# Three attention layers and a graph layer on one core: the last layer's m projection with nodes on partitions, and attention weights in two homes

## The chip, the core and the metric

The kernel runs on one core of one Trainium2 chip. The metric is the device time in microseconds (us) of one execution. Before the change it is 2632.8 us, the median of 3 runs (2630.99 to 2633.24).

## The reference, cut to what matters

128 graphs of 128 nodes with 256 features in float32 go through four layers, each `x = layernorm(x + layer(x))`. Layers 0 to 2 are masked attention with 4 heads of 64. Layer 3 is a graph layer with 8 heads of 32:

```python
m = embs @ map_w.T + map_b
sem = m.reshape(b, s, h, dk).transpose(0, 2, 1, 3)
norm = jnp.maximum(jnp.linalg.norm(sem, axis=-1, keepdims=True), COS_EPS)
n = sem / norm
cos = jnp.einsum('bhsd,bhtd->bhst', n, n)
cos = cos * (~sm).astype(cos.dtype)
cos_adj = (cos > THRESHOLD).astype(embs.dtype)
q = (m @ q_w.T + q_b).reshape(b, s, h, dk).transpose(0, 2, 1, 3)
k = (m @ k_w.T + k_b).reshape(b, s, h, dk).transpose(0, 2, 1, 3)
...
adj = cos_adj * p_attn
...
Ax = jnp.einsum('hbst,hbtd->hbsd', adj_h, sem_h)
AxW = Ax @ gcn_W.T
denom = adj_h.sum(-1, keepdims=True) + 1.0
out = jax.nn.relu(AxW / denom)
```

The step that matters is n: every node's m is cut into 8 heads of 32 numbers, and each head is divided by its own length. So 16 lengths belong to one node of a pair of graphs (2 graphs, 8 heads).

## The kernel before, in words

Two graphs make a tile; tiles alternate between two streams, s = 0 and 1, each with its own four PSUM banks (`psum[s][:, bank, :]`, 128 x 512 float32 each). A layer is 32 iterations (NT) of two blocks, one for each stream, so there are 192 attention blocks and 64 graph blocks. All five queues (TensorE, VectorE, ScalarE, GpSimd, SyncE) are written out by hand with semaphores: each engine executes its list in order, and a wait holds up all that stands behind it on that engine. FREED and FULL in the code are offsets into those semaphores' counts. In a block, `now`, `nxt` and `ending` are three tiles at different ages: while stream s finishes tile `now` and starts tile `nxt`, the other stream's tile `ending` is in the middle.

Projections are exact to float32 by splitting each operand in a high part of reduced type (F32R) and a low rest: `split_product` makes hi·hi, hi·lo and lo·hi, so one projection is 12 matmuls of 128 x 256. Weights lie split in `w_part` (attention) and `g_part` (graph layer), 4 matrices each.

At a change of attention layer VectorE splits the next layer's weights into the same `w_part`: `split_qkv` does Q, K and V at once (a copy and a subtraction of 128 x 1536, lines 1149 to 1162) after the last use of the old ones, `split_out` does the fourth one block pair later.

The graph layer's block in the order of TensorE (`graph`, lines 738 to 766) is: transposed gates of `now`; the new tile's x transposed; pairs of `ending`, half 0 (masks, scores and cosines); the second gates; `gated_values`; the m projection of `nxt` (`graph_project_m`); `transpose_out`; the k projection; the gates of `ending`; `square_sums`; pairs of `ending`, half 1; the q projection and the values' projection of `nxt`.

m comes out of `project_t` with features on partitions: bank 3 holds 2 x 128 features by 256 nodes. ScalarE adds the bias and squares it (`m_square`, line 934), adds the bias and copies it (`m_out`, 926). `square_sums` (line 665) multiplies the squares by `head_ones`, a block-diagonal matrix of ones, which both sums over a head's 32 partitions and spreads the sum over them: one matmul of 128 x 512 in plain float32. ScalarE turns the 128 x 512 sums into inverse norms by Ln and Exp (956, 958), and VectorE multiplies m by them in SBUF (`normalised`, 1188). The pairs of half 0 wait for that (`n_ready`).

Where a wait is mentioned below, "the chain of n" is this one from the m projection to the operand of the cosines.

## Time and profile before

| | |
|---|---|
| median of 3 runs | 2632.8 us |
| the profiled execution's own time | 2630.27 us |
| its span, first to last instruction | 2628.5 us |
| TensorE's mean granted clock | 0.999 of 2.4 GHz |
| TensorE busy | 2604.5 us (99%) |
| its weight loads, beside the matmuls | 2374.4 us (90%) |
| VectorE busy | 2082.0 us (79%) |
| ScalarE busy | 2103.5 us (80%) |
| GpSimd busy | 1032.4 us (39%) |
| DMA engines | 21.3% of 16 engines' span |

"Busy" is the time in which at least one instruction of the engine was under way. Matmuls are pipelined, so the durations of single ones overlap; what one costs is read from the starts of neighbours in the timeline, and so it is done below. An "x2" at the end of a matmul row counts records: a plain float32 matmul leaves two records, an F32R one leaves one.

### The profile page before, as it was taken

The page shows a single profiled execution, that of the slowest core. Times are in us where ns is not written, and L with a number is a line of the kernel's source. Part 1 is how long each engine was busy: PE and PEld are TensorE (multiplying, and loading weights), DVE is VectorE, ACT ScalarE, POOL GpSimd, SP SyncE. Part 2 cuts the span into 40 slices and gives each one's busy share as a digit, 9 for nine tenths or more (in the row PEclk, how much of TensorE's full clock was granted, in tenths as well). Part 3 has the DMA queues.
Part 4 walks back from the last instruction along what each step waited for, and adds up shares of the span by engine and source line. Part 5 has one row for each costly group of instructions (what it writes and reads, how often), then busy time and mean ns, then how long its engine had stood idle before and what let it go on. Part 6 is the DMA issues. An engine that isn't in the chain of part 4 may idle for free. (4 is left out here: it accounts for less than half of the span.)

```text
span 2628.5 us, 93314 instructions
## 1 busy us (share of the span) xinstructions
PE 2604.5 (99%) x31970; PEld 2374.4 (90%) x31970; DVE 2082.0 (79%) x6048; ACT 2103.5 (80%) x7749; POOL 1032.4 (39%) x1545
## 2 busy tenths in 40 slices
PE   9999999999999999999999999999999999999998
PEld 8999999999999999999999999988888888888887
DVE  6777787887777777788777777778888888888887
ACT  6777777777777777777777777788888888888887
POOL 3454545454444444454545454412222222122122
PEclk9999999999999999999999999999999999999999
DMA  2222222222222222222221222111121121221221
GB/s 83 68 59 68 59 68 59 68 62 80 63 64 63 66 61 67 60 82 68 60 68 60 68 61 66 59 56 58 54 62 54 58 62 51 61 62 50 62 62 42
DMA packets 231569, 164.72 MB, mean 63 GB/s; under 512 B 79344, under 2 KB 231536, under 8 KB 231536
## 3 DMA queue, kind: packets, MB, share of 16 engines
q1 hardware_dynamic: 231536, 164.31, 21.3%
q8 instruction: 17, 0.28, 0.0%
q14 instruction: 16, 0.13, 0.0%
HBM read 97.14 MB, written 67.11 MB: 62 GB/s over the span
## 5 line engine op out<-in xcount | busy, mean ns | idle before, releaser
L879 ACT ACTIVATE probs_all<-probs_all,neg_max 128x128 f32<-128x128 f32 x1536 | 596.1, 390 | 2.6 <-DVE neg_max L1088 2.1
L386 POOL TENSOR_TENSOR probs_all<-probs_all,rcp 128x512 f32<-128x512 f32 x192 | 200.0, 1042 | 698.6 <-DVE rcp L1094 698.6
L970 ACT ACTIVATE probs_all<-psum,neg_max 128x128 f32<-128x128 f32 x1024 | 367.2, 393 | 56.9 <-DVE neg_max L1201 56.9
L410 POOL TENSOR_SCALAR x_new<-y_sum,neg_mean,rstd 128x256 f32<-128x256 f32 x510 | 283.8, 564 | 140.3 <-ACT rstd L902 130.1
L1102 DVE COPY probs_t_all<-psum 128x512 f32<-128x512 f32 x192 | 132.9, 692 | 257.5 <-PE psum L523 257.3
L893 ACT ACTIVATE ot_hi<-psum 128x512 fp32r<-128x512 f32 x192 | 114.7, 597 | 272.0 <-PE psum L590 272.0
L491 PE MATMUL psum<-xt_hi,w_hi 128*128 128x256 f32 x1536 | 328.0, 295 | 2.1 <-DVE w_lo L1155 1.5
L491 PE MATMUL psum<-xt_lo,w_hi 128*128 128x256 f32 x1536 | 308.7, 283 | 0.0
L491 PE MATMUL psum<-xt_hi,w_lo 128*128 128x256 f32 x1536 | 307.4, 282 | 0.0
L1211 DVE SCALAR_TENSOR_TENSOR probs_all<-psum,probs_all 128x128 f32<-128x128 f32 x1024 | 246.9, 288 | 72.8 <-ACT probs_all L970 72.7
L879 ACT ACTIVATION_READ_ACCUMULATOR probs_all<-probs_all,neg_max 128x1 f32 x1536 | 288.2, 188 | 0.0
L1088 DVE TENSOR_REDUCE neg_max<-probs_all 128x4 f32<-128x512 f32 x384 | 263.7, 687 | 13.3
L491 PEld LDWEIGHTS psum<-xt_hi,w_hi 128*128 128x128 f32 x1536 | 234.2, 189 | 35.1 <-issue 35.1
L1082 DVE TENSOR_TENSOR probs_all<-psum,mask_add 128x512 f32<-128x512 f32 x384 | 261.5, 681 | 0.4 <-PE psum L566 0.4
L393 POOL TENSOR_TENSOR x_keep<-stage,bias_rows 128x512 f32<-128x512 f32 x192 | 248.2, 1293 | 3.2 <-DMA bias_rows<-in_attn_bo 1.8
L970 ACT ACTIVATION_READ_ACCUMULATOR probs_all<-psum,neg_max 128x1 f32 x1024 | 237.9, 232 | 0.0
L491 PEld LDWEIGHTS psum<-xt_hi,w_lo 128*128 128x128 f32 x1536 | 236.7, 189 | 0.0
L491 PEld LDWEIGHTS psum<-xt_lo,w_hi 128*128 128x128 f32 x1536 | 236.4, 189 | 0.0
L456 POOL TENSOR_SCALAR keep<-mask_words 128x2 f32<-128x2 uint8 x64 | 12.3, 193 | 537.9 <-DVE total L1235 537.9
L590 PE MATMUL psum<-probs_t_all,v_rows 128*64 128x128 f32 x3072 | 210.1, 279 | 3.8 <-DVE probs_t_all L1102 3.8
L566 PE MATMUL psum<-kt,qt 64*128 64x128 f32 x3072 | 213.6, 279 | 0.0
L1120 DVE BATCH_NORM_STATS2 bn<-y_sum 128x6 f32<-128x256 f32 x512 | 187.0, 408 | 27.6 <-POOL y_sum L446 27.5
(120 smaller groups left out, 7212.3 us busy)
## 6 DMA issues: line engine op xcount, KB each, us to landing
x_mid<-x_new SPq DMA_DIRECT2D x192, 256.0 KB, 2.1
stage<-x_mid SPq DMA_DIRECT2D x192, 256.0 KB, 2.7
stage<-in_x SPq DMA_DIRECT2D x64, 256.0 KB, 2.7
x_keep<-x_mid SPq DMA_DIRECT2D x64, 256.0 KB, 2.9
out<-x_new SPq DMA_DIRECT2D x64, 256.0 KB, 2.1
mask_words<-in_adj SPq DMA_DIRECT2D x256, 32.0 KB, 2.3
raw_w<-in_attn_w SPq DMA_DIRECT2D x2, 1024.0 KB, 5.9
raw_w<-in_gcn_w SPq DMA_DIRECT2D x1, 1024.0 KB, 6.0
```

The source lines that it names most:

```text
L386: pool.tensor_tensor(probs[s][:, 0], probs[s][:, 0], rcp[s][:, 0:H].unsqueeze(2).to_broadcast([P, H, N]), ALU.mult).then_inc(probs_ready[0 ...
L393: pool.tensor_tensor(x_keep[s][:].rearrange("p (b f) -> p b f", b=GB), stage[s][:], bias_rows[:].unsqueeze(1).to_broadcast([P, GB, D]), AL ...
L410: last = pool.tensor_scalar(x_new[s][:, b * D:(b + 1) * D], y_sum[s][:, b * D:(b + 1) * D], neg_mean[s][:, b:b + 1], rstd[s][:, b:b + 1], ...
L491: last = pe.matmul(dst, left[a](c), right[b](c), start=(k == 0), stop=(k == n - 1))
L566: last = pe.matmul(psum[s][:, SC0 + r, o:o + N], qt[s][rows, c, b * N:(b + 1) * N], kt[s][rows, c, b * N:(b + 1) * N], start=True, stop=True)
L590: last = pe.matmul(psum[s][r * DH:(r + 1) * DH, WK0, o:o + N], v_rows[s][:, v:v + DH], probs_t[s][:, r, c * GB + b, :], start=True, stop=True)
L879: last = act.activation(probs[s][:, b, h, :], probs[s][:, b, h, :], ACT.Exp, bias=neg_max[s][:, b * H + h:b * H + h + 1], accum_out=row_su ...
L970: last = act.activation(probs[s][:, p, i, :], psum[s][:, 2 * p + q, b * N:(b + 1) * N], ACT.Exp, bias=neg_max[s][:, p * 4 + i:p * 4 + i + ...
L1082: dve.tensor_tensor(probs_all[:, s, b * GF:(b + 1) * GF].rearrange("p (c f) -> p c f", c=DC), psum[s][:, SC0 + b, :].rearrange("p (c f) -> ...
L1088: dve.tensor_reduce(neg_max[s][:, b * H:(b + 1) * H], probs[s][:, b], AX_X, ALU.max, negate=True).then_inc(max_ready[b][s], 1)
L1120: last = dve.bn_stats(bn[s][:, b, :], y_sum[s][:, b * D:(b + 1) * D])
L1211: last = dve.scalar_tensor_tensor(probs[s][:, p, i, :], psum[s][:, 2 * p + q, o:o + N], THRESHOLD, probs[s][:, p, i, :], ALU.is_gt, ALU.mu ...
```

## The change

Part one, the last layer. `graph_project_m` now calls `project_rows`, so m comes out with nodes on partitions, bank 3 holding 128 nodes by 2 x 256 features, the same 12 matmuls. As the bias now runs along the free dimension, one matmul ahead of them (`pick` by `mb_part`, 128 x 512, F32R) puts it into the bank, and the 12 add to it. ScalarE squares the bank in one instruction, VectorE sums each 32 neighbours (`head_squares`, 128 x 512 to 128 x 16), ScalarE's Ln and Exp handle 128 x 16, VectorE multiplies the bank by the 16 inverse norms (`normalised`), TensorE transposes the result in 8 transposes of 64 rows (`transpose_m`) and ScalarE copies it (`m_out`). `square_sums` is gone. The order on the engines around it is changed as shown.

Part two, the weights. Layer 0 has its weights in `w_part`, layer 1 in `g_part`, layer 2 in `w_part`; each matrix is split apart in `split_ahead`, in the four blocks ahead of a layer's last four. The layer loops of TensorE and VectorE are written out (two bodies where there was a loop of two).

Part three, what goes with it: four DMAs that load the bias of m row by row, with the elements of 4 bytes apart, in `load_graph_weights`; memsets at the start; waits moved at the entry of the last layer.

```diff
-            def square_sums(t, s):
+            def transpose_m(t, s):
 
                 pe.wait_ge(scaled_ready[s], t + FREED)
-                pe.wait_ge(sq_ready[s], t + FULL)
-                pe.matmul(psum[s][:, 2, :], head_ones[:], flat["sq"][s], start=True, stop=True).then_inc(ss_psum[s], 1)
+                pe.wait_ge(k_ready[s], ATTN_ITS + t + FULL)
+                pe.wait_ge(n_ready[s], t + FULL)
+                pe.sem_inc(x_seen[s], 1)
+                for b in range(GB):
+                    for c in range(DC):
+                        for a in range(2):
+                            last = transpose_half(s, 1, c * GB + b, n_rows[s][:, b, c * P:(c + 1) * P], a)
+                last.then_inc(mt_psum[s], 1)
...
-                project_t(s, 3, WM, g_part).then_inc(m_psum[s], 1)
+                pe.matmul(psum[s][:, 3, :], pick[:], mb_part[:], start=True, stop=True)
+                project_rows(s, 3, xt[s], WM, g_part, True).then_inc(m_psum[s], 1)
...
             def graph(now, nxt, led=False):
                 for s, other, ending in ((0, 1, now), (1, 0, nxt)):
-                    if now is not None:
-                        transpose_gates(now, s, 1, 0)
-                    if nxt is not None:
+                    if nxt is not None:
+                        if led and s == 1:
+                            pe.wait_ge(y_ready[1], ATTN_ITS + FREED)
                         if not (led and s == 0):
                             graph_transpose_x(nxt, s)
+                    if now is not None:
+                        transpose_gates(now, s, 1, 0)
                     if ending is not None:
                         graph_pairs(ending, other, 0)
...
                     if nxt is not None:
+                        if led and s == 0:
+                            pe.wait_ge(mb_ready, 1)
                         graph_project_m(nxt, s)
-                    if now is not None:
-                        transpose_out(now, s)
-                    if nxt is not None:
                         graph_project_k(nxt, s)
                     if ending is not None:
                         transpose_gates(ending, other, 0, 0)
                         transpose_gates(ending, other, 0, 1)
-                    if nxt is not None:
-                        square_sums(nxt, s)
+                    if now is not None:
+                        transpose_out(now, s)
                     if ending is not None:
                         graph_pairs(ending, other, 1)
                     if nxt is not None:
+                        if led and s == 0:
+                            pe.wait_ge(fused_ready, 5)
+                        transpose_m(nxt, s)
                         graph_project_q(nxt, s)
                         graph_values(nxt, s)
...
             def m_out(t, s):
                 act.wait_ge(g_pair_psum[s], t * 2 + FREED)
+                act.wait_ge(mt_psum[s], t + FULL)
+                act.activation(halves(flat["m"][s]),
+                               psum[s][:, 1:3, 0:GB * P].rearrange("p a (g i) -> p a g i", i=HP), ACT.Copy) \
+                   .then_inc(m_ready[s], 1)
+
+            def m_square(t, s):
+                act.wait_ge(ss_ready[s], t + FREED)
                 act.wait_ge(m_psum[s], t + FULL)
...
+                act.activation(square[s][:], psum[s][:, 3, :], ACT.Square).then_inc(sq_ready[s], 1)
...
+                act.activation(log_sq[s][:], head_sq[s][:], ACT.Ln, bias=floor_col[:, 0:1]).then_inc(ss_log_ready[s], 1)
                 act.wait_ge(ss_log_ready[s], t + FULL)
-                act.activation(flat["sq"][s], flat["sq"][s], ACT.Exp, scale=-0.5).then_inc(inv_norm_ready[s], 1)
+                act.activation(inv_norm[s][:], log_sq[s][:], ACT.Exp, scale=-0.5).then_inc(inv_norm_ready[s], 1)
...
+            def split_ahead(layer, slot, done):
 
                 dve.wait_ge(raw_loaded, layer * 16 + 16)
-                for s in range(STREAMS):
-                    dve.wait_ge(v_psum[s], layer * NT + FREED)
-                split_weights(slice(WQ, WO), layer * 2 + 3, w_split)
-
...
+                if layer > 1:
+                    for s in range(STREAMS):
+                        dve.wait_ge(wo_psum[s], (layer - 1) * NT + FREED)
+                split_weights(slice(slot, slot + 1), layer * 4 + slot + 1, done, layer_part[layer])
...
+            def head_squares(t, s):
+                dve.wait_ge(inv_norm_ready[s], t + FREED)
+                dve.wait_ge(sq_ready[s], t + FULL)
+                dve.tensor_reduce(head_sq[s][:], square[s][:].rearrange("p (h d) -> p h d", d=DK), AX_X, ALU.add) \
+                   .then_inc(ss_ready[s], 1)
+
             def normalised(t, s):
+                dve.wait_ge(mt_psum[s], t + FREED)
                 dve.wait_ge(inv_norm_ready[s], t + FULL)
-                dve.scalar_tensor_tensor(flat["m"][s], flat["sq"][s], INV_NORM_MAX, flat["m"][s], ALU.min, ALU.mult) \
+                dve.scalar_tensor_tensor(n_rows[s][:].rearrange("p b (h d) -> p (b h) d", d=DK),
+                                         inv_norm[s][:].unsqueeze(2).to_broadcast([P, GB * GH, DK]), INV_NORM_MAX,
+                                         psum[s][:, 3, :].rearrange("p (h d) -> p h d", d=DK), ALU.min, ALU.mult) \
                    .then_inc(n_ready[s], 1)
...
                 sp.dma_start(cols[:], gcn_cols).then_inc(graph_raw_loaded, 16)
+                sp.wait_ge(mb_cleared, 1)
+                for r in (0, HP):
+                    for b in range(GB):
+                        sp.dma_start(mb_raw[r:r + 1, b * D:(b + 1) * D].rearrange("o (c p) -> o c p", p=P),
+                                     gcn_cols[:, 0, :].rearrange("p c -> c p").unsqueeze(0), allow_slow_non_contiguous=True).then_inc(mb_loaded, 16)
                 sp.wait_ge(const_ready, 9)
```

TensorE's list in a graph block, from the gates of `ending` to the cosines of half 1. First before (line 523: transposes of 64 rows; 665: `square_sums`; 682: masks; 690: scores and cosines):

```order
L523 MATMUL psum<-ident,probs_all 128x64 [waits gate1_ready1]
L523 MATMUL psum<-ident,probs_all 128x64 x7
L664 REGISTER_ALU [waits scaled_ready0]
L665 MATMUL psum<-square,head_ones 128x512 [waits sq_ready0]
L682 MATMUL psum<-mask_add,ident_bf 128x256 x2
L682 MATMUL psum<-mask_add,ident_bf 128x256 [waits gt0_ready1]
L682 MATMUL psum<-mask_add,ident_bf 128x256 [waits gt1_ready1]
L690 MATMUL psum<-kt,qt 128x128 x8
L690 MATMUL psum<-m_rows 128x128 x8
```

And the same place in the changed kernel (540: transposes of 64 rows; 750: `transpose_out`; 699: masks; 705: scores and cosines):

```order
L540 MATMUL psum<-ident,probs_all 128x64 [waits gate1_ready1]
L540 MATMUL psum<-ident,probs_all 128x64 x7
L750 MATMUL psum<-ident,out_t 128x128 [waits out_t_ready0]
L750 MATMUL psum<-ident,out_t 128x128 x3
L699 MATMUL psum<-mask_add,ident_bf 128x256 x2
L699 MATMUL psum<-mask_add,ident_bf 128x256 [waits gt0_ready1]
L699 MATMUL psum<-mask_add,ident_bf 128x256 [waits gt1_ready1]
L705 MATMUL psum<-kt,qt 128x128 x8
L705 MATMUL psum<-m_rows 128x128 x8
L678 REGISTER_ALU [waits k_ready0,scaled_ready0]
L540 MATMUL psum<-ident,n_rows 128x64 [waits n_ready0]
L540 MATMUL psum<-ident,n_rows 128x64 x7
```

`square_sums` is gone, `transpose_out` has moved to its place from between the m and k projections, and the transposes of n stand behind the cosines, with waits for n and for k.

VectorE's list at the end of the first of the two graph blocks, before (1211: gates; 1244: `output_rows`; 1219: `gt0`; 1120: statistics; 1201: maxima):

```order
L1211 SCALAR_TENSOR_TENSOR probs_all,gate_sum<-psum,probs_all 128x128
L1242 REGISTER_ALU
L1244 SCALAR_TENSOR_TENSOR probs_all<-psum,total 128x512 [waits out_rows_psum0,scale_step0]
L1219 COPY probs_t_all<-psum 128x8x64 [waits gt0_psum1]
L1120 BN_STATS bn<-y_sum 128x6 [waits y_ready0]
L1120 BN_STATS bn<-y_sum 128x6
L1125 BN_AGGR mean_var<-bn 128x2 [waits bn_ready0,ones_ready]
L1125 BN_AGGR mean_var<-bn 128x2
L1201 TENSOR_REDUCE neg_max<-psum 128x4 [waits g_pair_psum1,exp0_ready1]
```

And in the changed kernel (1234: gates; 1203: `head_squares`; 1242: `gt0`; 1267: `output_rows`; 1209: `normalised`; 1224: maxima; 1135: statistics):

```order
L1234 SCALAR_TENSOR_TENSOR probs_all,gate_sum<-psum,probs_all 128x128
L1202 REGISTER_ALU [waits inv_norm_ready0]
L1203 TENSOR_REDUCE head_sq<-square 128x16 [waits sq_ready0]
L1242 COPY probs_t_all<-psum 128x8x64 [waits gt0_psum1]
L1265 REGISTER_ALU
L1267 SCALAR_TENSOR_TENSOR probs_all<-psum,total 128x512 [waits out_rows_psum0,scale_step0]
L1209 SCALAR_TENSOR_TENSOR n_rows<-inv_norm,psum 128x512 [waits inv_norm_ready0,mt_psum0]
L1224 TENSOR_REDUCE neg_max<-psum 128x4 [waits g_pair_psum1,exp0_ready1]
L1135 BN_STATS bn<-y_sum 128x6 [waits y_ready0]
```

The sum of squares stands ahead of `gt0`, `output_rows` behind it, `normalised` ahead of the maxima, and the statistics behind the first maxima.

## Rows read from the trace of the kernel before

**Rows 1.** a stretch of 30 us: PE, PEld, DVE, ACT, POOL busy, PEclk, DMA

```profile
2040.00:2070.00 30.00, 29.98 (x416) 24.92 (x408) 24.76 (x102) 25.78 (x103) 6.26 (x12) 1.00 0.18 55
```

**Rows 2.** TensorE's timeline over one graph block: start us, us, line, shapes, count

```profile
2003.68 1.12 PE L665 MATMUL psum<-square,head_ones 128*128 128x512 f32 x2
2004.65 0.60 PE L682 MATMUL psum<-mask_add,ident_bf 128*128 128x256 bf16 x4
2005.18 0.73 PE L690 MATMUL psum<-kt,qt 32*128 32x128 f32 x16
...
2006.28 0.50 PE L491 MATMUL psum<-xt_hi,g_hi 128*128 128x256 f32 x2
2006.62 0.40 PE L491 MATMUL psum<-xt_lo,g_hi 128*128 128x256 f32 x2
2006.86 0.40 PE L491 MATMUL psum<-xt_hi,g_lo 128*128 128x256 f32 x2
...
2015.13 0.64 PE L735 MATMUL psum<-ident,out_t 128*128 128x128 f32 x4
2015.52 0.48 PE L491 MATMUL psum<-xt_hi,g_hi 128*128 128x256 f32 x2
2015.84 0.39 PE L491 MATMUL psum<-xt_lo,g_hi 128*128 128x256 f32 x2
...
2017.11 0.71 PE L523 MATMUL psum<-ident,probs_all 64*128 64x64 f32 x16
2017.75 1.13 PE L665 MATMUL psum<-square,head_ones 128*128 128x512 f32 x2
```

**Rows 3.** waits: engine and line, what it waited for: total us, times, longest

```profile
PEld psum L707 <- DVE probs_all L1211: 8.9, 36, 1.0
```

**Rows 4.** ScalarE's timeline in the graph stage

```profile
2010.62 0.35 ACT L899 ACTIVATE log_var<-mean_var,eps_col 128x2 f32<-128x2 f32 x1
2011.00 0.20 ACT L902 ACTIVATE rstd<-log_var 128x2 f32<-128x2 f32 x1
...
2017.89 0.60 ACT L978 ACTIVATE probs_t_all<-psum 128x512 f32<-128x512 f32 x1
2018.38 0.83 ACT L950 ACTIVATE kt<-psum,fused_b 128x256 f32<-128x256 f32 x2
```

**Rows 5.** VectorE's timeline in the graph stage

```profile
2012.08 0.68 DVE L1201 TENSOR_REDUCE neg_max<-psum 128x4 f32<-128x512 f32 x1
2012.68 0.68 DVE L1067 TENSOR_TENSOR xt_lo<-psum,xt_hi 128x512 fp32r<-128x512 f32 x1
...
2017.86 0.69 DVE L1219 COPY probs_t_all<-psum 128x512 f32<-128x512 f32 x1 [0.26 <-PE psum L523]
```

**Rows 6.** VectorE's timeline where layer 0 ends

```profile
563.94 0.96 DVE L1153 CAST w_hi<-raw_w 128x1536 fp32r<-128x1536 f32 x1 [0.56 <-PE psum L491]
564.93 2.00 DVE L1155 TENSOR_TENSOR w_lo<-raw_w,w_hi 128x1536 fp32r<-128x1536 f32 x1
```

**Rows 7.** GpSimd's timeline at the same place

```profile
563.50 1.83 POOL L410 TENSOR_SCALAR x_new<-y_sum,neg_mean,rstd 128x256 f32<-128x256 f32 x2 [0.66 <-ACT rstd L902]
```

**Rows 8.** waits of TensorE: total us, times, longest

```profile
PE psum L590 <- DVE probs_t_all L1102: 3.8, 2, 1.9
PE psum L491 <- DVE y_sum L1115: 1.7, 1, 1.7
...
PE psum L523 <- DMA stage<-x_mid: 0.7, 1, 0.7
```

**Rows 9.** all engines' timeline inside layer 0

```profile
546.00 1.10 POOL L410 TENSOR_SCALAR x_new<-y_sum,neg_mean,rstd 128x256 f32<-128x256 f32 x2 [0.66 <-ACT rstd L902]
...
547.26 0.69 DVE L1102 COPY probs_t_all<-psum 128x512 f32<-128x512 f32 x1 [1.37 <-PE psum L523]
```

**Rows 10.** SyncE's queue where layer 2 begins: start us, us, issue

```profile
1156.99 2.02 SPq L315 DMA_DIRECT2D tail_w<-in_gcn_tail  x4
1159.50 0.40 SPq L256 DMA_DIRECT2D stage<-x_mid  x1
```

160 lines of the change are left out of this document (83 added, 77 removed).

## The prediction, on record before the changed kernel ran

> **What bounds the kernel now.** I read the page's busy times first: TensorE is busy 99% of the span, VectorE 79%, ScalarE 80%, GpSimd 39%. A busy TensorE can hide waits, so the stretches of 30 us come next: in the last layer TensorE has 29.98 of 30.00 at the full clock (2.4 GHz), while VectorE and ScalarE have 24.76 and 25.78 [rows 1]. Then the timeline of one graph block, read by the starts of neighbours: one `square_sums` starts at 2003.68, the next at 2017.75, so a block takes 14.07 us and has no hole that the rows show [rows 2]. The waits name only a small one: the weight loads of the transposed gates wait 8.9 us in 36 cases for VectorE's gates [rows 3]. So TensorE's own list sets the time, and a change counts by what it takes off that list, as long as no other engine comes late. There are 64 graph blocks, 32 iterations by two streams. I count 62 of them as running in the steady rhythm, leaving one at each end.
>
> **The graph block on TensorE, step by step.** Removed: `square_sums`, 2004.65 less 2003.68, 0.97 us [rows 2]. Removed too: an interruption. Behind `transpose_out` the first pair of projection products takes 0.32 us (2015.52 to 2015.84), where a pair in the middle takes 0.24 (2006.62 to 2006.86) [rows 2]; with m and k now adjacent, 0.08 goes. `transpose_out` itself (0.39) only moves. The 12 matmuls of m remain 12 of the same size.
>
> Added: the bias matmul, F32R with 512 columns. No row has this form. Its lower bound is two products of 256 columns, 0.24 us; its upper bound one record of plain float32 with 512 columns, half of 0.97, 0.49. I take 0.24, as it has the type of the 256-column products. Added: 8 transposes of 64 rows. Sixteen take 0.64 (2017.11 to 2017.75), so 8 take 0.32; and they cut in between two kinds of work. A change of kind costs up to 0.10 by the first pair behind the cosines (2006.28 to 2006.62, 0.34 against 0.24), so 0.32 to 0.42, and I take 0.37 [rows 2].
>
> The Trainium skill, TensorEngine Tiling (Array Packing), section Key Properties, says that changing the tiling mode, not just the tile, drains TensorE. This speaks against the change, which puts 64-row work between 32-row cosines and 128-row projections. The trace agrees in kind, with its 0.34 against 0.24; by the rule in full the transposes would cost 0.42, and the end would come some 3 us later.
>
> Sum of the work: -0.97 - 0.08 + 0.24 + 0.37 = -0.44 us a block (from -0.49 to -0.06 with all upper bounds).
>
> **Waits in the graph block.** One goes. Gates of half 1 now stand behind one maximum instead of two on VectorE, whose operations of 128 x 512 from PSUM start 0.60 apart (2012.08, 2012.68) though each lasts 0.68 [rows 5]. The 8.9 us of [rows 3] over 64 blocks are 0.14 each, but parts of them are hidden behind matmuls in flight; I count half, -0.07.
>
> One comes. Masks of half 1 wait for `gt0` (third mask) and `gt1` (fourth). `gt0` starts 0.75 after the 16 transposes start (2017.86 against 2017.11) and takes 0.69, so the bank is free after 1.44 [rows 2, 5]. Before, TensorE had the transposes, `square_sums` and two masks in between: 0.64 + 0.97 + 0.27 = 1.88. Now it has the transposes, `transpose_out` and two masks: 0.64 + 0.39 + 0.27 = 1.30 (two masks are half of 2004.65 to 2005.18). So 0.14 of wait is new [rows 2].
>
> Then the chain of n. Counted from the start of the 16 transposes: ScalarE's `gt1` starts at 0.78 and leaves ScalarE free at 1.27 (2018.38 less 2017.11). Ln and Exp of 128 x 16 are not in the trace; the nearest are those of 128 x 2, Ln at 2010.62 and Exp at 2011.00 for 0.20, 0.58 together [rows 4], which end at 1.85. VectorE meanwhile has `gt0` (from 0.75, 0.60 in pitch) and `output_rows` to 1.95, then `normalised`, an operation of 128 x 512 from PSUM like `gt0`, 0.69: 2.64, with some 0.1 for the semaphore 2.74. ScalarE's k copy (0.83) ends at 2.68 [rows 4, 5]. TensorE reaches the transposes of n at 0.64 + 0.39 + 1.63 + 0.14 = 2.80. So n is ready 0.06 early: no wait, but no cover. Behind it in TensorE's queue stand the q and values projections and with them the next block, so each 0.1 us that it comes late costs 62 x 0.1 = 6.2 us. I take 0, and as bounds 0 and a whole operation of VectorE, 0.6 a block.
>
> VectorE gets `head_squares`, 0.60 in pitch, and ScalarE loses more than it gets (two halves become one operation, 128 x 512 becomes 128 x 16 twice). VectorE's 24.76 of 30 are 11.6 of a block of 14.07; with 0.6 more they are 12.2 of about 13.7, still under the bound [rows 1].
>
> Block: -0.44 - 0.07 + 0.14 = -0.37 us; 62 blocks give -23 us.
>
> **The attention layers.** The split of 128 x 1536 twice holds up VectorE's `probs_t` copy, for which TensorE waits 3.8 us in two cases, 1.9 each [rows 6, 8]. Both go, -3.8. In their place are 8 splits of 128 x 512: a copy and a subtraction, a third of (0.96 + 2.00), 0.99 us, and about 1.1 with two starts. They stand in VectorE's gap of 1.37 us ahead of that same copy [rows 9], so they fit, if nothing slows them. GpSimd's `x_new` falls into the gap (546.00 against the copy at 547.26), and beside the large split `x_new` took 1.83 us instead of 1.10 [rows 7, 9]: the two engines hold each other up. `x_new` lost 0.7 there, about one small subtraction (a third of 2.00), so a split may lose 0 to 0.7 here; GpSimd works in less than half of the time, and I take 0.2, times 8 is +1.6 (0 to 5.6).
>
> The Trainium skill, SBUF — State Buffer, section Who interferes with whom, says that VectorE's copy in its two-port mode and its operations with two SBUF inputs share a port with GpSimd, which one of them holds for the whole instruction. The 1.83 against 1.10 agrees; by that rule a split that is always blocked would cost the upper 0.7.
>
> The layer loops written out repeat instructions that the other engines' lists match one for one; I count 0.
>
> **The DMAs of the bias.** SyncE issues four small DMAs in 2.02 us, and the stage load right behind them at 1159.50 is the one for which TensorE waits 0.7 [rows 8, 10]. Four more DMAs, of 256 elements each, stand ahead of it: +2.0 of issue if all of it shows, while the kernel before it is 1.9 us earlier there already. I take +1.5, from 0 to +5, as their landing is not in the trace.
>
> **The entry to the last layer.** TensorE waits 1.7 us for VectorE ahead of m [rows 8]. The new waits let m start at once, but with no other tile in flight the transposes of n wait for the whole chain, and the time comes back: 0, from -1.7 to +2. Memsets at the start fall into VectorE's idle time: 0.
>
> **Sum.** The profiled execution took 2630.3 us, 1.8 over its span: 2630.3 - 23 - 3.8 + 1.6 + 1.5 = 2606.6. The median of the runs lies 2.5 higher, so I forecast 2609.
>
> **The rivals.**
> Late n, slower: if `head_squares` is not done when `gt0` could start, because ScalarE's squaring stands behind the exps of `ending`, then `gt0`, and with it the masks and n, are late by a whole operation, 0.6 us. The block then costs -0.37 + 0.6 = +0.23, in all 62 x 0.6 = 37 us over the forecast: 2646. It decides from 0.37 us of lateness on. For it speaks the margin of 0.06; against it that ScalarE's list is shorter than before.
> Partly late: 0.25 of wait in each block, 15 us: 2624.
> More gain: the mask's wait of 0.14 hides behind matmuls in flight, and the gates' wait goes whole; -0.58 a block, 62 x 0.21 = 13 us better: 2596.
> The element-wise DMAs hold the queue: 1024 elements of 4 bytes. The stage load behind them is late not by 2 but by some 15 to 20 us, once: about 2625.
> The change doesn't do what it says: should some wait undo the transposes' overlap by rows, 8 would cost as `transpose_out`'s four twice, 0.78 instead of 0.37, which is 25 us: 2634, no gain left. I hold this for covered by the 16 that overlap.
>
> **How the numbers follow.** Forecast 0.55, more gain 0.13, partly late 0.14, DMA 0.08, late n 0.07, no overlap 0.03. Differences under 0.2%, about 5 us, can't be told from no change. Faster by more than that is below 2627.5: the forecast, more gain, nine in ten of partly late and half of the DMA case, 0.85. Slower (above 2638) is late n, 0.07. The rest, 0.08, is the same. The range, 2594 to 2627, holds the first three and a part of the DMA case, and leaves out about 2 in 10.
>
> **What would show it.** Right: the distance between two like matmuls of neighbouring graph blocks is 13.7 us; the bias matmul takes 0.24 to the next start; the third mask of half 1 starts 1.44 behind the gates' transposes; the 1.9 us waits are gone. Wrong: TensorE waits for `n_rows` by name (late n), or for the stage load for more than 5 us at the start of layer 2 (DMA), or the bias matmul takes 0.5; or the block stands at 14 us with VectorE above 90% busy.

## The result, and the profile after

The changed kernel takes 2625.57 us (median of 9 runs, 2623.05 to 2627.13), the kernel before 2632.43 in the same comparison (9 runs, 2630.41 to 2633.43). The ratio is 0.9973, with a 95% interval from 0.9964 to 0.9982: 6.9 us less, where 23 were forecast. The profiled execution took 2623.05 us, 7.2 less than the one of before. It is the fastest of its nine, so the trace below shows the changed kernel at its best.

The page of the changed kernel, its line of busy times:

```profile
PE 2591.7 (99%) x32418; PEld 2384.6 (91%) x32418; DVE 2124.8 (81%) x6127; ACT 2028.7 (77%) x7621; POOL 1028.5 (39%) x1545
```

TensorE is still the one that is always busy, so the time is in its list and in its holes. First its waits (engine and line, what it waited for: total us, times, longest), those after the first layer's start:

```profile
PE psum L540 <- DMA stage<-x_mid: 6.5, 1, 6.5
PE psum L540 <- DVE n_rows L1209: 2.8, 1, 2.8
PE psum L722 <- DVE probs_all L1234: 2.5, 2, 1.7
PE psum L750 <- ACT out_t L1005: 1.7, 1, 1.7
...
PE psum L540 <- DVE probs_all L1234: 0.9, 1, 0.9
PE psum L699 <- DVE probs_t_all L1242: 0.5, 1, 0.5
PE psum L602 <- DVE probs_t_all L1117: 0.2, 1, 0.2
```

Of [rows 8] the two waits of 1.9 us for `probs_t_all` are down to one of 0.2, and the 1.7 for `y_sum` is gone. The wait for the stage load has grown from 0.7 to 6.5 us. Where the last layer begins there is a new one of 2.8 for `n_rows`, with two short ones behind it (0.9 and 0.5), and one of 1.6 for `xt_lo`, which the kernel before had there, is gone too. Where the kernel ends, the wait for `out_t` has grown from 0.3 to 1.7 and those for the last gates from 1.1 to 2.5 in sum.

Then the place of the 6.5 us. SyncE's queue, which answers to [rows 10]:

```profile
1152.29 6.42 SPq L327 DMA_DIRECT2D mb_raw<-in_gcn_cols  x4
1158.75 2.41 SPq L331 DMA_DIRECT2D tail_w<-in_gcn_tail  x4
1161.68 0.41 SPq L267 DMA_DIRECT2D stage<-x_mid  x1
```

The four DMAs of the bias take 6.42 us to issue, 1.6 each, where those of `tail_w` take 0.6 and a stage load 0.41. Everything ahead of them in this queue is early by as much as TensorE: `raw_w` is issued at 1150.53, against 1155.22 in the kernel before. TensorE's timeline right behind:

```profile
1164.53 0.69 PE L540 MATMUL psum<-ident,stage 64*128 64x64 f32 x8 [6.47 <-DMA stage<-x_mid]
1164.98 1.09 PE L540 MATMUL psum<-ident,probs_all 64*128 64x64 f32 x16
1165.83 2.05 PE L578 MATMUL psum<-kt,qt 64*128 64x128 f32 x16
1167.82 1.63 PE L602 MATMUL psum<-probs_t_all,v_rows 128*64 128x128 f32 x16
1169.38 0.50 PE L507 MATMUL psum<-xt_hi,w_hi 128*128 128x256 f32 x2
```

and the same matmuls in the kernel before:

```profile
1163.44 0.47 PE L523 MATMUL psum<-ident,stage 64*128 64x64 f32 x8 [0.71 <-DMA stage<-x_mid]
1163.72 0.69 PE L523 MATMUL psum<-ident,probs_all 64*128 64x64 f32 x16
1164.21 1.14 PE L566 MATMUL psum<-kt,qt 64*128 64x128 f32 x16
1165.29 1.09 PE L590 MATMUL psum<-probs_t_all,v_rows 128*64 128x128 f32 x16
```

TensorE reaches this load at 1158.06 (1164.53 less 6.47), 4.7 us earlier than before (1162.73), and leaves the next three groups 3.1 us later than before: 1169.38 against 1166.31. The same `kt,qt` matmuls last 2.05 instead of 1.14. The stretch shows why (busy us of PE, PEld, DVE, ACT and POOL, then the granted clock, 1.00 being 2.4 GHz), with the entry to the last layer below it:

```profile
1140.00:1170.00 30.00, 23.53 (x274) 22.11 (x274) 17.15 (x36) 15.65 (x52) 10.91 (x15) 0.89 0.38 101
...
1710.00:1740.00 30.00, 25.86 (x313) 22.73 (x312) 17.81 (x69) 18.89 (x74) 3.03 (x9) 0.94 0.22 66
```

In both the engine stood still and then ran at 1.2 GHz, the lower of its two clocks, for a while. In the kernel before both stretches of the same bounds show 1.00.

Last a graph block in the steady part, which answers to [rows 2]:

```profile
2003.10 0.71 PE L540 MATMUL psum<-ident,probs_all 64*128 64x64 f32 x16
2003.75 0.66 PE L750 MATMUL psum<-ident,out_t 128*128 128x128 f32 x4
2004.24 0.75 PE L699 MATMUL psum<-mask_add,ident_bf 128*128 128x256 bf16 x4
2004.92 0.73 PE L705 MATMUL psum<-kt,qt 32*128 32x128 f32 x16
2005.47 0.62 PE L705 MATMUL psum<-m_rows 32*128 32x128 f32 x16
2006.06 0.46 PE L540 MATMUL psum<-ident,n_rows 64*128 64x64 f32 x8
2006.45 0.50 PE L507 MATMUL psum<-xt_hi,g_hi 128*128 128x256 f32 x2
...
2013.70 0.50 PE L665 MATMUL psum<-mb_part,pick 128*128 128x512 f32 x1
```

VectorE makes n in time for TensorE's transposes at 2006.06, and has a wait of its own ahead of `gt0`:

```profile
2003.85 0.69 DVE L1242 COPY probs_t_all<-psum 128x512 f32<-128x512 f32 x1 [0.43 <-PE psum L540]
...
2005.12 0.68 DVE L1209 SCALAR_TENSOR_TENSOR n_rows<-inv_norm,psum 128x512 f32<-128x512 f32 x1
```

The bias matmul starts at 1999.87 and again at 2013.70, 13.83 us apart, and at 2027.67, 13.97 later; before it was 14.07. Over many blocks: the 16 transposes of the third block start at 1734.21 before and 1738.84 after, those 61 blocks later at 2597.17 and 2587.17. That is 14.15 and 13.91 us a block, 0.24 less instead of 0.37.

The same marks divide the whole difference of the spans, 2621.2 less 2628.5, by place (us):

```
place                                      forecast   measured   from
to the stage load of layer 2, arriving       -2.2       -4.7     1158.06 / 1162.73
the bias DMAs and the half clock behind      +1.5       +7.7     to 1169.38 / 1166.31
entry to the last layer                       0         +1.7     L646 1700.91 / L634 1697.96, to the third block
steady graph blocks                         -23        -14.6     61 x 0.24
the end                                       0         +2.7     2587.17 to 2621.2 / 2597.17 to 2628.5
```

The five measured terms give -7.2; the spans differ by 7.3. The other 0.1 lies between the second place and the third.

### The profile page after: what moved, and what is told of

Same layout as the page of the kernel before. It is cut to its first block, busy times and chain, and to the rows that moved or that the text cites. A ratio compares the mean times of both kernels' runs of the same rounds, so it can differ in the third digit from the quotient of the medians.

```text
span 2621.2 us, 94242 instructions
## 1 busy us (share of the span) xinstructions
PE 2591.7 (99%) x32418; PEld 2384.6 (91%) x32418; DVE 2124.8 (81%) x6127; ACT 2028.7 (77%) x7621; POOL 1028.5 (39%) x1545
## 2 busy tenths in 40 slices
DMA packets 232608, 164.82 MB, mean 63 GB/s; under 512 B 80376, under 2 KB 232568, under 8 KB 232568
## 4 chain that ended last, share of the span: by engine, by line
PE 97%; ACT 1%; DVE 1%; SPq 0%; issue 0%; DMA 0%; DVEq 0%; POOL 0%; ACTq 0%; POOLq 0%
PE psum L507 57%; PE psum L540 9%; PE psum L602 7%; PE psum L578 7%; PE psum L705 5%; PE psum L740 3%; PE psum L722 3%; PE psum L699 2%; PE psum L750 1%; PE psum L665 1%; PE psum L516 1%; ACT probs_all L985 0%; SPq L327 0%; ACT probs_all L897 0%; PE psum L634 0%
## 5 line engine op out<-in xcount | busy, mean ns | idle before, releaser
L985 ACT ACTIVATE probs_all<-psum,neg_max 128x128 f32<-128x128 f32 x1024 | 361.0, 380 | 90.2 <-DVE neg_max L1224 86.0
L985 ACT ACTIVATION_READ_ACCUMULATOR probs_all<-psum,neg_max 128x1 f32 x1024 | 224.4, 219 | 0.0
L507 PE MATMUL psum<-xt_hi,w_hi 128*128 128x256 f32 x1024 | 218.4, 295 | 2.1 <-DVE w_lo L1173 1.5
L507 PE MATMUL psum<-xt_hi,g_hi 128*128 128x256 f32 x1024 | 217.6, 294 | 0.0
L507 PE MATMUL psum<-xt_lo,w_hi 128*128 128x256 f32 x1024 | 206.3, 283 | 0.0
L507 PE MATMUL psum<-xt_lo,g_hi 128*128 128x256 f32 x1024 | 205.4, 282 | 0.0
L507 PE MATMUL psum<-xt_hi,w_lo 128*128 128x256 f32 x1024 | 204.7, 281 | 0.0
L507 PE MATMUL psum<-xt_hi,g_lo 128*128 128x256 f32 x1024 | 204.4, 281 | 0.0
L1224 DVE TENSOR_REDUCE neg_max<-psum 128x4 f32<-128x512 f32 x256 | 175.2, 685 | 26.9 <-PE psum L705 26.9
```

Source lines behind the costliest of these rows:

```text
L507: last = pe.matmul(dst, left[a](c), right[b](c), start=(k == 0 and not opened), stop=(k == n - 1), skip_group_check=opened)
L985: last = act.activation(probs[s][:, p, i, :], psum[s][:, 2 * p + q, b * N:(b + 1) * N], ACT.Exp, bias=neg_max[s][:, p * 4 + i:p * 4 + i + ...
```

## The experiments

Each was run in five rounds beside the kernel before, whose median was 2632.2 to 2632.7 us. The changed kernel's 2625.57 is what the variants of it are compared with.

**The form of the bias DMAs.** A row of the bias is an input of its own; SyncE reads it four times:

```diff
-  sp.dma_start(mb_raw[r:r+1, b*D:(b+1)*D].rearrange("o (c p) -> o c p", p=P),
-               gcn_cols[:, 0, :].rearrange("p c -> c p").unsqueeze(0), ...)
+  sp.dma_start(mb_raw[r:r+1, b*D:(b+1)*D], gcn_row)
```

> The four bias DMAs of the changed kernel read 256 separate floats each; here each reads one contiguous row of 1 KB, from the same place in SyncE's list. Theory A (their element-wise form costs: 1.6 us each to issue, and TensorE's wait of 6.5 us with half clock behind it): the issue falls to 0.5 us each, the stage load behind them starts 4.4 us earlier, TensorE waits under 2.5 us for it, the matmuls behind are at full clock; 2625.6 falls by 6 to 8 us to 2617.6 to 2619.6. Rival B (any four more DMAs in this place cost the same, since each one waits for the queue): within 1.5 us of the changed kernel. Rival C (the wait goes but the time is taken back at the next boundary, by VectorE or GpSimd being late there): the wait for the stage is short and the time falls by under 3 us.

2617.66 us (2615.67 to 2624.97), ratio to before 0.9945 [0.9933, 0.9957]: 7.9 less than the changed kernel. SyncE's queue and TensorE's wait:

```profile
1152.90 1.51 SPq L327 DMA_DIRECT2D mb_raw<-in_gcn_row  x4
...
1156.65 0.41 SPq L267 DMA_DIRECT2D stage<-x_mid  x1
```

```profile
PE psum L539 <- DMA stage<-x_mid: 1.6, 1, 1.6
```

Theory A holds: 1.51 us of issue instead of 6.42, the load 5.0 us earlier, and the first projection behind it at 1163.15 instead of 1169.38. But the profiled execution is the second longest of its six (2621.19 us), only 1.9 less than that of the changed kernel. It loses most of these 6.2 us again at half clock, around the entry and at the end, from 2580 to 2610 for one:

```profile
1680.00:1710.00 30.00, 25.99 (x234) 24.00 (x233) 21.40 (x51) 17.46 (x59) 11.08 (x20) 0.94 0.19 61
...
2580.00:2610.00 30.00, 25.63 (x302) 21.58 (x305) 20.32 (x94) 17.46 (x78) 6.95 (x13) 0.90 0.09 28
```

The changed kernel's trace has 1.00 in both stretches.

**Their place.** The same element-wise DMAs, two iterations later:

```diff
+  with sp.Fori(2, 4) as t: ...
+  <the four DMAs of the bias>
+  with sp.Fori(4, NT) as t: ...
```

> The four element-wise DMAs are kept as they are, but SyncE issues them two iterations later, inside the steady part of layer 2, where each stage load is issued some 13 us before TensorE uses it. Theory A' (what costs is the place, where SyncE is already behind; 6.4 us of issue in a place with slack costs nothing): 2625.6 falls by 6 to 8 us, the same as with contiguous rows, and no wait for a stage load above 1.5 us is in the trace. Rival (the element-wise DMAs hold their queue beyond the issue, and whatever load stands behind them is late): a new wait for a stage load of 3 us or more two iterations later, and the time within 3 us of 2625.6.

2619.95 us (2619.62 to 2620.68), ratio 0.9951 [0.9938, 0.9964]: 5.6 less. The wait for the stage load at this place is 0.96 us, no other for a stage load is above 1, and the four DMAs take 4.00 us to issue there instead of 6.42. The place alone removes most of the cost. The gain is a little short of 6 to 8, and the trace shows where the rest goes: TensorE reaches the products without a reader at the end of the kernel 5.9 us earlier than in the changed kernel (2591.85 against 2597.77), and the stretch from there to the end takes 26.45 us instead of 23.43, with the same waits, at a granted clock of 0.89 from 2580 to 2610.

**The order of the last iteration.** ScalarE and VectorE take the order of before where no next tile exists:

```diff
   graph_exps(ending, other, 0, 0)
+  if now is not None and nxt is None: out_copy(now, s)
   graph_exps(ending, other, 0, 1)
...
+  if nxt is None: graph_maxima(now, s, 1, 1); gate(now, s, 1, 0)
+  else:           gate(now, s, 1, 0); graph_maxima(now, s, 1, 1)
```

> Only the last iteration differs from the changed kernel: where no next tile exists, ScalarE copies out_t between the two groups of exps of the other stream, and VectorE takes both maxima ahead of the gates, as in the kernel before. In the changed kernel the stretch from the first idle products of the end to the end of the span takes 23.43 us against 20.89 before. Theory D (the new order of ScalarE and VectorE, made for the steady blocks, lengthens the end: TensorE waits 1.73 us for out_t instead of 0.34, and 1.66 for the last gates instead of 0.30): the stretch goes back to 20.9 and the time falls by 2.5 us. Rival (the end is late because stream 1's chain starts later, by the block's new order on TensorE, so the two waits only move): under 0.8 us.

2620.08 us (2619.8 to 2621.9), ratio 0.9955 [0.9942, 0.9968]: 5.5 less, more than either theory gives. In the trace both waits are back near their size of before (1.1 in two cases and 0.3):

```profile
PE psum L722 <- DVE probs_all L1237: 1.3, 2, 1.1
...
PE psum L750 <- ACT out_t L1005: 0.3, 1, 0.3
```

and the span is 2618.1 us, 3.1 below that of the changed kernel. The stretch that theory D speaks of takes 21.06 us (2597.04 to the end) instead of 23.43, so 2.4 of the forecast 2.5 are there. The other 0.7 of the span lies ahead of it, where the kernels are the same, and the rest of the 5.5 is in runs that were not profiled. It stays open; their mean clocks are 0.997 and 0.998, those of the changed kernel mostly 0.996.

**The second part alone**, on the kernel before (two homes, eight splits ahead):

> The kernel before with only the second part of the change: attention weights in two homes, split two or three iterations ahead; the last layer is as before. Theory (the two waits of 1.9 us for the copy of probs_t go, and at layer 2 TensorE arrives at its stage load 4.7 us earlier, where it then waits more than the 0.7 us of before, since that load doesn't come earlier by itself): the time falls by 2 to 4.7 us from 2632.4, 3.8 if the load keeps up; the wait for the stage at layer 2 tells: 0.7 us or up to 3. Rival (eight small splits beside GpSimd cost what the two waits gave): within 1 us of the kernel before.

2625.89 us (2625.6 to 2627.38), ratio 0.9976 [0.9967, 0.9985]: 6.3 less than before, nearly as much as the whole change, and more than the theory's 4.7. The span is 4.5 shorter. The 11 runs have a mean clock of 0.998 to 1.000, those of the kernel before 0.997 to 0.999. Its stage load waits 1.6 us:

```profile
1159.62 0.46 PE L525 MATMUL psum<-ident,stage 64*128 64x64 f32 x8 [1.59 <-DMA stage<-x_mid]
```

**The last layer alone**, the changed kernel with the split of before:

> The changed kernel without its second part: the attention weights in one home, split at the boundary as before; the new last layer, its four element-wise DMAs and its entry and end stay. Theory J (the parts don't add, since both meet at the stage load of layer 2: TensorE's earlier arrival there is worth nothing while SyncE is late with its DMAs, so without the second part TensorE only arrives later at the same late load): against the changed kernel only the first boundary's 2.0 us is lost, and the wait for the stage falls from 6.5 to some 4 us: 2627 to 2628.5. Rival K (the parts add: the second part alone gave 6.3 us, so its removal costs these): 2631.9. By the forecast's own terms the last layer alone should have given 19 us.

2631.32 us (2628.27 to 2635.49), ratio 0.9999 [0.9989, 1.0008]: no gain that can be told from none. Theory J, with 2627 to 2628.5, fell. The wait for the stage load is not shorter:

```profile
1157.00 6.68 SPq L327 DMA_DIRECT2D mb_raw<-in_gcn_cols  x4
```

```profile
PE psum L540 <- DMA stage<-x_mid: 6.8, 1, 6.8
PE psum L607 <- DVE probs_t_all L1122: 4.1, 3, 1.9
```

SyncE begins with these DMAs at 1157.00 here and at 1152.29 in the changed kernel: it stands behind the stores of layer 1, which come later when TensorE does. So SyncE's lateness is relative to the pipeline. In the medians the parts add, as rival K says: 6.3 and 1.4 alone (the interval of the 1.4 includes zero), 6.9 together. The spans of the profiled executions don't add so well, -4.5 and +0.8 alone and -7.3 together; the one of the last layer alone has a mean clock of 0.996, the other two 0.999 and 0.998.

**The entry.** The q projection of the first tile stands ahead of the transposes of n:

```diff
   pe.wait_ge(fused_ready, 5)
+  graph_project_q(nxt, s)
   transpose_m(nxt, s)
-  graph_project_q(nxt, s)
+  if not (led and s == 0): graph_project_q(nxt, s)
```

> Only the first block of the last layer differs from the changed kernel: the q projection of its first tile, 12 matmuls or 1.4 us, which doesn't need n, stands ahead of the 8 transposes of n instead of behind them. In the changed kernel TensorE waits there 2.81 us for n_rows, and the rows show half clock from 1714.9 to 1718.2. Theory E (the chain squares, sums, Ln, Exp, product is exposed once, and the hole brings the half clock behind it): the wait falls to 1.4 us, the entry gets 1.4 us shorter, and 1.5 to 1.7 us more if the clock stays full: 2625.6 falls by 1.4 to 3.1. Rival F (the second stream's chain, for which TensorE waits 0.85 and 0.46 us later, ends last in any case): these waits grow by what the first one loses, and the time is within 0.7 us.

2623.22 us (2621.86 to 2624.44), ratio 0.9967 [0.9955, 0.9979]: 2.4 less. The wait for `n_rows` is 1.4 instead of 2.8, those of 0.8 and 0.5 behind it don't grow, and the stretch from 1710 to 1740 has the full clock. From the entry to the third block it is 35.10 us instead of 37.93: 1.4 of wait and 1.4 of half clock, which is theory E. The end takes 1.3 of these 2.8 us back, at a granted clock of 0.94 from 2580 to 2610.

**All three repairs** (rows, last iteration, entry):

> The changed kernel with three of the repairs at once: bias rows read by contiguous DMAs, the order of ScalarE and VectorE of the end as before in the last iteration, and q ahead of the transposes of n in the first block. If the three one-off costs are apart from each other, their gains add: 7.9 and 5.5 us as measured alone (of the second, 2.5 to 3.1 us by the trace) and 1.4 to 3.1 us: 2625.6 less 11.8 to 14.1, so 2611.5 to 2613.8. Rival (what is saved at one place brings half clock at another, as the run with contiguous rows showed a granted clock of 0.94 at the entry and 0.91 at the end): over 2615, with the mean clock below 0.997.

2610.96 us (2609.27 to 2611.4), ratio to before 0.9919 [0.9905, 0.9932]: 14.6 less than the changed kernel and 21.3 less than before, a little better than the 11.8 to 14.1 of the theory. No version with the right result is faster. That the forecast's 2609 comes near is luck: the steady blocks give 14.8 us here, not 23, and the boundaries 4.7, not 2.2. Its entry stretch runs at full clock (here with 28.67 us of TensorE where the changed kernel has 25.86):

```profile
1710.00:1740.00 30.00, 28.67 (x415) 24.55 (x415) 23.81 (x94) 22.28 (x95) 1.87 (x3) 1.00 0.14 40
```

**The hole filled.** The changed kernel, with 36 products without a reader in the wait for the stage load:

> The changed kernel with 36 products of 128 columns, whose results nobody reads, ahead of the wait for the late stage load of layer 2: 5.2 of the 6.5 us of the hole are filled, and the load still comes when it comes. Theory (the 6.8 us at half clock behind the hole are due to the hole): the wait that is left is 1.3 us, the granted clock of the stretch from 1140 to 1170 is 1.00 instead of 0.89, the matmuls behind take 2.9 us again instead of 4.9, and the time falls by 2 us to 2623.6. Rival (the half clock comes at a fixed place of the program or for another reason): the clock still falls there and the time stays within 0.7 us of 2625.6.

2623.87 us (2622.33 to 2627.64), ratio 0.9972 [0.9961, 0.9982]: 1.7 less than the changed kernel in the medians. The products took 8.2 us instead of the 5.2 that I counted, so the transposes start at 1166.04, 1.5 us later than in the changed kernel, and the place itself gains only 0.5 (first projection at 1168.90 instead of 1169.38), as do the spans. The stretch with its clock, and TensorE's timeline:

```profile
1140.00:1170.00 30.00, 30.00 (x350) 28.73 (x350) 16.85 (x36) 16.05 (x54) 10.92 (x15) 1.00 0.37 102
```

```profile
1157.90 8.20 PE L619 MATMUL psum<-ident 128*128 128x128 f32 x72
1166.04 0.47 PE L540 MATMUL psum<-ident,stage 64*128 64x64 f32 x8
```

The clock is 1.00 instead of 0.89, and from the first transpose to the first projection it is 2.9 us (1166.04 to 1168.90) instead of 4.85. The half clock here is the hole's doing, and costs 2.0 us of the 7.7.

**The weights of the last layer later still**, and 9 such products at the entry, both on the kernel with the three repairs:

> The kernel with the three repairs (2611.0), and all loads of the last layer's weights, with the bias rows and the four small ones of tail_w, issued two iterations later in layer 2, where stage loads have slack. Theory: the wait of 1.6 us for the stage load at the start of layer 2, which is that of SyncE's list there, goes: 1.6 us less, 2609.4. Rival (it waits for the stores of layer 1 that the load needs, not for SyncE's list): the wait stays, within 0.7 us of 2611.0.

> The same with 9 products of 128 columns whose results nobody reads, 1.3 us, in the wait for the first n, which is 1.4 us by now. Theory (the half clock at the entry comes from TensorE's hole there; with the hole filled the clock stays): the granted clock of the entry stretch is 1.00, and the time is up to 1.7 us less in runs in which it fell, with a smaller spread. Rival (with the hole at 1.4 us the clock stays full anyway, as 2611.0 at a mean clock of 0.999 suggests): no difference within 0.7 us.

2610.99 us (2609.95 to 2611.84) and 2612.15 (2611.26 to 2614.07). In the first, the wait of 1.6 us at the start of layer 2 is gone, so it was SyncE's list, as the theory says. But one of 0.9 comes where the loads now stand:

```profile
1194.29 0.46 PE L550 MATMUL psum<-ident,stage 64*128 64x64 f32 x8 [0.86 <-DMA stage<-x_mid]
```

The time did not follow, as the rival said, though for another reason. The trace also has half clock behind the entry, where the kernel with the three repairs and the same wait of 1.4 us for n has none:

```profile
1710.00:1740.00 30.00, 28.70 (x386) 24.93 (x386) 22.71 (x93) 21.15 (x89) 1.86 (x3) 0.94 0.14 39
```

With the products in that wait the clock is no better, 0.94 in this stretch and 0.94 in the one before it. So the theory fell, and so did the rival's ground that the clock stays full anyway. The products cost 1.2 us, more than its 0.7: they take 2.1 us where 1.3 was counted.

**The bias matmul left out** (the cosines are of m without its bias):

> The bias matmul is left out, so m lacks its bias in the cosines. Forecast's price: 0.24 us by its type, of the 0.34 from its start to the next (the other 0.10 is the change of kind behind the gated values, which falls to the next matmul): 64 x 0.24 = 15.4 us less, 2610.2, block 13.67. Rival (0.34 goes whole): 21.8 us less, 2603.8. Rival (the chain of n, now 0.2 us ahead of its transposes, or VectorE ends last once TensorE's list is shorter): a wait for n_rows by name in each block, and less than 8 us.

2609.7 us (2608.34 to 2613.27), ratio 0.9918 [0.9904, 0.9931]: 15.9 less, 0.25 for each of 64. The forecast's price of 0.24 holds, though from the start of this matmul to the next it is 0.30 to 0.34.

**Six and two of the q matmuls ahead of the masks of half 1:**

```diff
   transpose_out(now, s)
+  graph_project_q(nxt, s, 0)      # the first 6, or 2, of 12
   graph_pairs(ending, other, 1)
```

> In each block 6 of the 12 q matmuls (0.72 us) move from behind the cosines of half 1 to ahead of its masks. In the changed kernel the third mask waits 0.26 us for gt0, 16.8 us in 64 cases. Theory G (this wait is real time of TensorE's list, and more work between the gates' transposes and the masks hides it, at the price of one more change of kind, 0.08 to 0.10): 0.16 to 0.18 a block, 62 blocks, 10 to 11 us less: 2615 to 2616, the block at 13.74. Rival H (the 0.26 overlaps matmuls still in flight, since the four masks take 0.68 against 0.53 with no wait: real cost 0.15): 0.05 a block, 3 us less. Rival I (the cosines come 0.46 us later, the gates of half 1 with them, for whose transposes VectorE is ready 0.7 us early now): a wait for gates by name in each block, and the time no better than 2625.

> As the variant with 6 q matmuls ahead of the masks, but with 2 (0.24 us). With 6, TensorE waited in each block ahead of the transposes of x for VectorE's gates, 0.2 to 0.4 us, and the block grew by 0.5: the gates end 0.3 us ahead of these transposes in the changed kernel, not the 0.7 that I read at the transposes of the gates. Theory L (2 matmuls and one change of kind, 0.32 in all, less the 0.15 that the mask's wait costs, make everything behind 0.17 later, within the 0.3): no wait for gates, and 0.15 less 0.08: 0.07 a block, 4 us less than 2625.6. Rival M (the price of the change of kind, 0.10, and the mask's wait are about equal, and the gates are at their limit): within 2 us, or slower by up to 10.

2656.64 us (2655.45 to 2657.69), ratio 1.0095 [1.008, 1.0111], and 2628.41 (2627.51 to 2631.16), 0.9986 [0.9977, 0.9995]: 31 and 2.8 us slower than the changed kernel. TensorE with the six:

```profile
2004.72 0.63 PE L516 MATMUL psum<-ident,stage 128*128 128x128 f32 x4 [0.41 <-DVE probs_all L1238]
...
2013.18 0.66 PE L752 MATMUL psum<-ident,out_t 128*128 128x128 f32 x4
2013.59 0.48 PE L507 MATMUL psum<-xt_hi,g_hi 128*128 128x256 f32 x2
...
2014.39 0.61 PE L701 MATMUL psum<-mask_add,ident_bf 128*128 128x256 bf16 x4
2014.93 0.73 PE L707 MATMUL psum<-kt,qt 32*128 32x128 f32 x16
```

The masks' wait is gone, four take 0.54 instead of 0.68, and `transpose_out` takes 0.41 instead of 0.49. But the cosines come later, and the transposes of x, which wait for the gates of this stream, now stand there by name: 0.41 us. Over all blocks the bias matmuls are 14.40 us apart (first at 1708.6, last at 2615.8), 0.5 more. That is rival I, but the wait is at the transposes of x: I had read the gates' margin at their own transposes (0.7 us), not at these ahead of them (0.3). With two matmuls it is rival M: theory L's 4 us don't come, and the time is 2.8 us worse.

**The squares summed twice**, on the kernel with the three repairs:

> The kernel with the three repairs (2611.0), in which VectorE sums the squares of each tile twice: one more operation of 128 x 512, 0.60 us of its time, in each of the 64 blocks, right ahead of gt0. Theory N (VectorE waits there 0.43 us for the gates' transposes, so only 0.2 us of the 0.6 reach gt0; with it come the mask, n and the cosines 0.2 later): the block grows by 0.2, 12 us in all, 2623. Rival O (the forecast's margins: n has no cover, so the whole 0.6 counts): 37 us, 2648. Rival P (the 0.43 us and the overlap of neighbours hide it): under 3 us.

2616.52 us (2616.41 to 2620.0), ratio 0.9942 [0.9928, 0.9955]: 5.6 more, between P and N. The transposes of the gates of the third block and those 61 blocks later:

```profile
1734.97 0.71 PE L540 MATMUL psum<-ident,probs_all 64*128 64x64 f32 x16
...
2586.54 0.71 PE L540 MATMUL psum<-ident,probs_all 64*128 64x64 f32 x16
```

13.96 us a block, against 13.90 with the sum made once (1729.56 to 2577.71). Of 0.60 us of VectorE's time 0.06 reaches the steady block, 3.4 us in all. VectorE's own wait ahead of `gt0`, 0.43 us a block with the sum made once, is gone and took up most of it; the third mask waits 0.32 instead of 0.26. The rest of the 5.6 is not in the steady blocks; at the entry the wait for `n_rows` is 2.0 us instead of 1.4 and the one for `gt0` 1.1 instead of 0.5.

## Why the prediction was wrong, by its own steps

Set against its own terms by place, the forecast lacks 8.4 us in the steady blocks, 6.2 at the bias DMAs, 2.7 at the end and 1.7 at the entry, and the boundaries gave 2.5 more than it said. So the steps that failed are, above all, the size of the block's saving and the price of the bias DMAs.

**The bias DMAs (+1.5 forecast, +7.7 measured): the first to fail in order of time.** The range 0 to +5 was taken from four DMAs of another form: `tail_w`'s, 0.5 us each. A DMA of 256 single floats takes 1.6 to issue, so the load behind stood not 2 but 6.4 us further back. The Trainium skill, DMA: Bandwidth & Descriptors, section Rules for kernel authors, says that a last dimension with strides becomes one descriptor for each element. The traces agree: the changed kernel moves 232,608 packets, the one with contiguous rows 231,584, which is 1024 fewer for the same bytes, and issues these four DMAs in 1.51 us instead of 6.42. The rival that named this place priced it at 15 to 20 us, two to two and a half times what it was, and its sign, a wait of more than 5 us for the stage load, came. That its time, 2625, is the measured one is coincidence, since the other terms missed as well. I also gave the hole no second cost: 2.0 of the 7.7 are matmuls at half clock behind it. And I set the earlier arrival against the DMAs ("the kernel before it is 1.9 us earlier there already"), which the queue refutes: SyncE's list is early by the same 4.7 us as TensorE, and the last layer alone waits 6.8 where the whole change waits 6.5.

**The block (-0.37 forecast, -0.24 measured): right in kind, with one term too small and one put at nothing.** By the rows of one block of each: `square_sums` -0.97 and the interruption -0.08, as forecast; the bias +0.23 (0.24); the wait for the gates of half 1 -0.07 (-0.07); the mask's wait +0.15 (0.14). The transposes of n cost 0.44 where I took 0.37: 0.39 to the next start and 0.05 on the cosines ahead of them. And `transpose_out`, which "only moves", takes 0.49 in its new place instead of 0.39. That gives -0.20 for this pair of blocks. The mean is 0.04 better, since in the neighbouring block the gates' wait was longer (0.22 us in the kernel before) and goes as well. In the sum itself the upper bound of the work, -0.06, is wrong: -0.97, -0.08, +0.49 and +0.42 give -0.14.

The Trainium skill, TensorEngine Tiling (Array Packing), section Key Properties, says that changing the tiling mode drains TensorE. By that rule in full the forecast put the transposes of n at 0.42 (it took 0.37), and the rows with 0.44 agree. At `transpose_out`, which now follows transposes of 64 rows, they don't: with the same transposes ahead and six q matmuls behind it takes 0.41, 0.02 more than before. So most of its 0.10 goes with the masks that now follow it.

**The chain of n: no wait in the steady blocks, as forecast.** n is made at 2005.80 (VectorE's operation starts at 2005.12 and takes 0.68) and used at 2006.06, 0.26 early instead of 0.06. Late n, slower, did not come. VectorE had more cover than the forecast gave it: it waits 0.43 us ahead of `gt0`, so with the squares summed twice 0.6 us more of its time costs only 0.06 a block.

**The entry (0 forecast, from -1.7 to +2; +1.7 measured).** The waits of 1.7 us and of 1.6 (for `xt_lo`, which the forecast does not name) went. One of 2.8 came, with 0.85 and 0.46 behind it and some 1.4 us lost at half clock. The mechanism was named, its middle was set too low, and the half clock was left out.

**The end (not priced; +2.7).** Written for the steady block, the new orders hold in the last iteration too, where nothing overlaps them: `out_copy` stands behind eight exps instead of four, and a gate ahead of the last maxima. TensorE waits 1.73 instead of 0.34, and 1.66 instead of 0.30. I had left one block at each end out of the count, as if they cost what they did before.

**The boundaries (-2.2 forecast, -4.7 measured).** The waits of 1.9 went, as forecast. Each boundary had cost 2.06 in all: the stage transposes were 10.81 us apart there (563.76 to 574.57) where 8.75 is the rhythm, so 4.1 came back for both. The +1.6 for the splits is the term that was mis-sized: with the four of layer 0 beside it (527.77 to 555.39) TensorE keeps its rhythm: 510.74 to 563.22 for six tiles, in the kernel before 511.29 to 563.76. A split took 0.42 and 0.93 us, more than the third of the large one (0.99 in sum) from [rows 6], and still fitted the gap of [rows 9]. The last 0.5 us TensorE has before the first split already (484.50 against 485.05); that is not explained.

**The signs.** The waits of 1.9 us are gone, and TensorE never waits for `n_rows` in the steady blocks. But the block is 13.83 to 13.97 us, not 13.7, with VectorE busy 81% of the span. The weights of the third mask of half 1 are loaded 1.49 us behind the start of the gates' transposes (2004.59 against 2003.10), about the 1.44 forecast for it.

The time lay inside the range; the gain was a third of the forecast.

## What to carry to other kernels

Price a DMA by its form, not by its bytes, and look at what stands behind it in the issuing engine's queue: 4 KB in single floats cost 7.7 us where the queue was late, and the same DMAs two iterations later gave 5.6 of them back. When an order is rewritten for the steady loop, cost the first and the last iteration by themselves: entry and end gave back 4.4 of the 14.6 us here. And read a margin at the first instruction that waits, which need not be the one that uses the data.

## What the runs showed of the hardware

A hole of TensorE, a stretch in which it waits, can cost more than its length. Behind the wait of 6.5 us in the changed kernel it ran at 1.2 GHz, and with products that nobody reads in that hole the clock stayed at 1.00. Behind the wait of 2.8 us at the entry it ran at 1.2 GHz in every trace that has it.

For shorter waits the length does not tell. At the entry a wait of 2.6 us (two q matmuls ahead) left 1.00 from 1710 to 1740, and one of 2.0 (squares twice) 0.94; one of 1.4 us gave 1.00 in the kernel with the three repairs, and 0.94 with the weights later, where the slow stretch begins only at 1717.0, behind two shorter waits. The waits of 1.7 and 1.6 in the kernel before left 1.00. At the end a wait of 1.7 us goes with 1.00 from 2580 to 2610 in the changed kernel and with 0.90 in the one with contiguous rows. And the latter ran at 1.2 GHz with no wait of TensorE right ahead: at 1695.95, behind a group of matmuls of one column and some small ones, `tail_w` by `raw_g` takes 1.99 us to the next start instead of 1.09, and the granted clock from 1696 to 1698 is 0.50. What decides between these cases no run here shows.

The single runs of a kernel mostly follow the mean granted clock: with the bias rows contiguous, 2615.67 us at 0.999, 2617.71 at 0.998 and 2624.97 at 0.995. The kernel before has 0.997 to 0.999, the changed one 0.995 to 0.998, the one with the three repairs 0.999 in all five runs. So one profiled execution can miss a part of what a change costs by its holes.
